# A fused token, attention and expert kernel: who takes the value product out of PSUM, and where the filler matmuls stand

### What is the reference?

```python
h = concat([silu(patches @ W1 + b1) @ W2 + b2, txt], axis=1)    # 64 x 81 x 256
# 1. causal attention, 16 heads of 16
q, k, v = split(layernorm(h) @ w_attn.T)
att = softmax(q @ k.T / 4 + alibi)
h = h + (att @ v) @ w_proj.T
# 2. mixture of attention heads: 8 experts of 128, two chosen per token, relative positions
src = layernorm(h);  xn = layernorm(src) * ln1_w + ln1_b
p = softmax(q2 @ k2.T + rel)
x = src + sum_e gate_e * (p_e @ v2) @ o_w[e]
# 3. mixture of 16 feed-forward experts, two chosen per token, all of them computed
xn = layernorm(x) * ln2_w + ln2_b
h = h + x + sum_e gate_e * (relu(xn @ w1[e] + b1[e]) @ w2[e] + b2[e])
```

### What does the change do?

In the first attention, ScalarE copies the value product and the row sums from PSUM to SBUF (`y_raw`); the scores of b+2 wait for this copy, and VectorE takes the reciprocal and the product from SBUF. A filler unit can be taken in halves of three matmuls: the unit that stood behind the scores of b+2 now stands half ahead of the value product and half behind it. The unit that followed the wait for the last sequence now precedes it. VectorE copies the second half of `nT`, and ScalarE the first. In the second attention VectorE takes the factors of b+1 before the maximum of b+2.

```diff
+        y_raw = qe_flat[:, (DC + 1) * GT:...]     # in SBUF room that is free in this stage
+        y_rec = qe_flat[:, (DC + 1) * GT + 4 * DC * T:...]
 # TensorE: fill() as a generator that yields after each half of a unit
+                def halves(gb):
+                    for kind, e in UNITS:
...
+                left = halves(gb) if do_b else iter(())
                 def fill(n):
+                    for _ in islice(left, 2 * n):
+                        pass
+                def half():
+                    for _ in islice(left, 1):
+                        pass
 # scores of b >= 2
-                        pe.wait_ge(y1_dve.sem, y1_dve.at(g, b - 1))
+                        pe.wait_ge(y1_act.sem, y1_act.at(g, b - 1))
 # the loop over the sequences
                     p1_transposes(b, (2,))
+                    half()
                     y1_product(b)
+                    half()
                     if b + 2 < NB:
                         s1_scores(b + 2)
-                    fill(1)
-
+
+                fill(1)
                 pe.wait_ge(y1_dve.sem, y1_dve.at(g, NB))
-                fill(1)
 # before the gate logits
-                pe.wait_ge(xnT_act.sem, xnT_act.at(g, 2))
+                pe.wait_ge(xnT_act.sem, xnT_act.at(g, 1))
+                pe.wait_ge(xnT_dve.sem, xnT_dve.at(g, 1))
 # ScalarE
+                def y1_out(b):
+                    act.wait_ge(y1_ps.sem, y1_ps.at(g, b + 1))
+                    if b >= 2:
+                        act.wait_ge(y1_dve.sem, y1_dve.at(g, b - 1))
+                    A_(y_raw[:, b % 2], pa[2 * (b % 2) + 1][:, 0:2 * DC * T].rearrange("p (k m t) -> p k m t", k=2, m=DC),
+                       ACT.Copy).then_inc(y1_act.sem, 1)
...
                     if b + 1 < NB:
-                        s1_soft(b + 1, (0, 1))
+                        s1_soft(b + 1, (0,))
+                    y1_out(b)
+                    if b + 1 < NB:
+                        s1_soft(b + 1, (1,))
                     fill(1)
 # VectorE
-                def y1_out(b):
-                    dve.wait_ge(y1_ps.sem, y1_ps.at(g, b + 1))
-                    y = pa[2 * (b % 2) + 1][:, 0:2 * DC * T].rearrange("p (k m t) -> p k m t", k=2, m=DC)
-                    step(g, V.reciprocal(y_rec[:, b % 2], y[:, 1]))
-                    V.tensor_tensor(yT[:, :, b * T:(b + 1) * T], y[:, 0], y_rec[:, b % 2], ALU.mult).then_inc(y1_dve.sem, 1)
+                def y1_norm(b):
+                    dve.wait_ge(y1_act.sem, y1_act.at(g, b + 1))
+                    step(g, V.reciprocal(y_rec[:, b % 2], y_raw[:, b % 2, 1]))
+                    V.tensor_tensor(yT[:, :, b * T:(b + 1) * T], y_raw[:, b % 2, 0], y_rec[:, b % 2], ALU.mult).then_inc(y1_dve.sem, 1)
...
                     fill(1)
-                    y1_out(b)
+                    y1_norm(b)
+                    fill(1)
                     if b + 2 < NB:
                         s1_bias(b + 2, (0, 1))
-                    fill(1)
...
                 fill(FILL_LN - 4)
+                dve.wait_ge(xnT_ps.sem, xnT_ps.at(g, 2))
+                V.tensor_scalar(nT[:, 1, :], pa[1][:, 0:GT], ln1[:, 0, 1:2], ln1[:, 1, 1:2], ALU.mult, ALU.add).then_inc(xnT_dve.sem, 1)
...
                     if b + 1 < NB:
                         s2_total(b + 1)
+                        s2_factor(b + 1)
                     if b + 2 < NB:
                         s2_top(b + 2)
-                    if b + 1 < NB:
-                        s2_factor(b + 1)
```

More of the change, by code:

```diff
@@ L178, in build @@
         gparts = sb("gparts", [TT, NT, 5, EF])
-        y_rec = ctxT[:].rearrange("p e t -> p (e t)")[:, 2 * NB * D:2 * NB * D + 2 * DC * T].rearrange("p (i m t) -> p i m t", i=2, m=DC)
+        y_raw = qe_flat[:, (DC + 1) * GT:(DC + 1) * GT + 2 * 2 * DC * T].rearrange("p (i k m t) -> p i k m t", i=2, k=2, m=DC)
+        y_rec = qe_flat[:, (DC + 1) * GT + 4 * DC * T:(DC + 1) * GT + 6 * DC * T].rearrange("p (i m t) -> p i m t", i=2, m=DC)
         gate_rows = ctxT[0:NB * NP].rearrange("p e t -> p (e t)")[:, EA * GT - PT:EA * GT]
@@ L277, in build @@
         p1T_act = signal("p1T_act", 3 * NB)
-        xnT_act = signal("xnT_act", 2)
+        xnT_act = signal("xnT_act")
+        xnT_dve = signal("xnT_dve")
+        y1_act = signal("y1_act", NB)
         qe_act = signal("qe_act", EA)
@@ L521, in body @@
             def body(g, do_b, do_next):
-                left = iter(UNITS if do_b else [])
-                gb = g - 1
                 ups = 0
-                def fill(n):
-                    nonlocal left, gb, ups
-                    for kind, e in islice(left, n):
+                def halves(gb):
+                    nonlocal ups
+                    for kind, e in UNITS:
                         if kind == "up":
@@ L545, in fill @@
                                           start=False, stop=(c == DC - 1))
-                            last.then_inc(up_ps.sem, 1)
-                            ups = e + 1
+                                if c == DC - 1:
+                                    last.then_inc(up_ps.sem, 1)
+                                    ups = e + 1
+                                yield
                         else:
@@ L558, in fill @@
                                           start=False, stop=False)
-                            last.then_inc(down_ps.sem, 1)
-                            if e == EF - 1:
-                                for m in range(DC):
+                                if m == DC - 1:
+                                    last.then_inc(down_ps.sem, 1)
+                                if e == EF - 1:
                                     mm(p_acc[m][:, 0:GT], b2_hi[:, m * 128:(m + 1) * 128], g2T[:, :],
@@ L565, in fill @@
                                        start=False, stop=True).then_inc(acc_ps.sem, 1)
+                                yield
+                gb = g - 1
+                left = halves(gb) if do_b else iter(())
+                def fill(n):
+                    for _ in islice(left, 2 * n):
[3 more added lines that the diff above has]
+                        pass
                 def gates_transposed(gb):
@@ L814, in body @@
                     gb = g
-                    left = iter(UNITS)
+                    left = halves(gb)
                     gates_transposed(gb)
@@ L942, in body @@
                 fill(FILL_LN)
[L943 to L948, removed]
+                act.wait_ge(xnT_ps.sem, xnT_ps.at(g, 1))
+                if not do_b:
+                    act.wait_ge(w_late.sem, W_LATE)
+                A_(nT[:, 0, :], pa[0][:, 0:GT], ACT.Identity, scale=ln1[:, 0, 0:1],
+                   bias=ln1[:, 1, 0:1]).then_inc(xnT_act.sem, 1)
                 fill(1)
```

### What does the profiler show before the change?

One profiled execution on the slowest core, in us unless ns is written; L12 is line 12 of the kernel. 1 busy time (PEld: TensorE's weight loads), 2 busy tenths in 40 slices (PEclk: granted clock), 3 DMA queues, 4 the chain that ended last, 5 costly groups with the idle time before them and its releaser, 6 DMA issues.

```text
span 2135.2 us, 40459 instructions
## 1 busy us (share of the span) xinstructions
PE 1895.8 (89%) x15072; PEld 1590.6 (74%) x15072; DVE 1175.6 (55%) x3011; ACT 764.8 (36%) x1649; POOL 340.0 (16%) x342
## 2 busy tenths in 40 slices
PE   5688998989999898998989899898998989899987
PEld 4566777777777787877877787777877777777767
DVE  3536564565646646464565546546554664656444
ACT  2133333334333343333334333333433334333332
POOL 1112110121202112020121202112120211211010
PEclk8589999989999999999999999999999999999897
DMA  3222311223122221311323131222312122231122
GB/s 109 75 68 61 92 44 46 82 64 89 43 70 61 72 77 47 104 44 52 84 67 87 46 94 37 69 77 72 89 42 81 53 70 77 67 94 28 46 74 57
DMA packets 154126, 144.74 MB, mean 68 GB/s; under 512 B 70753, under 2 KB 141802, under 8 KB 149866
## 3 DMA queue, kind: packets, MB, share of 16 engines
q1 hardware_dynamic: 152042, 136.84, 23.7%
q10 hardware_dynamic: 1920, 5.31, 0.7%
HBM read 109.60 MB, written 32.51 MB: 67 GB/s over the span
## 4 chain that ended last, share of the span: by engine, by line
PE 59%; issue 20%; DVE 12%; ACT 4%; DMA 2%; POOL 2%; SPq 1%; DVEq 0%; ACTq 0%; POOLq 0%
PE pa L715 7%; PE pa L699 7%; PE pa L602 5%; PE pa L615 4%; PE p_up L542 3%; PE p_acc L554 3%; DVE ctxT L1296 3%; PE pa L516 3%; PE p_up L543 3%; PE p_up L544 3%; PE pa L469 2%; PE pa L628 2%; PE pa L660 2%; PE p_acc L556 2%; PE p_acc L557 2%
## 5 line engine op out<-in xcount | busy, mean ns | idle before, releaser
L887 ACT ACTIVATE hid_hi<-gated 128x324 fp32r<-128x324 f32 x256 | 121.0, 473 | 462.5 <-PE p_acc L557 361.4
L1234 DVE SCALAR_TENSOR_TENSOR gated<-p_up,ff_b,gate 128x324 f32<-128x324 f32 x256 | 141.2, 552 | 113.7 <-PE p_up L544 104.7
L554 PE MATMUL p_acc<-hid_hi,w_hi 128*128 128x324 f32 x512 | 192.9, 377 | 2.0 <-DVE hid_lo L1202 2.0
L1076 POOL TENSOR_TENSOR scores_room<-scores_room,s2max 108x486 f32<-108x486 f32 x128 | 128.3, 1002 | 414.3 <-DVE s2max L1291 414.3
L542 PE MATMUL p_up<-xn_hi,w_hi 128*128 128x324 f32 x512 | 181.9, 355 | 9.6 <-DVE yT L1297 9.6
L774 PE MATMUL pa<-turns,ctxT 128*108 128x256 f32 x768 | 175.2, 381 | 0.5 <-ACT ctxT L981 0.5
L556 PE MATMUL p_acc<-hid_hi,w_lo 128*128 128x324 f32 x512 | 165.5, 323 | 0.0
L557 PE MATMUL p_acc<-hid_lo,w_hi 128*128 128x324 f32 x512 | 165.3, 323 | 0.0
L543 PE MATMUL p_up<-xn_hi,w_lo 128*128 128x324 f32 x512 | 165.1, 322 | 0.0
L602 PE MATMUL pa<-qeT,sr 64*108 64x81 f32 x1536 | 105.4, 286 | 66.4 <-DVE yT L1297 63.5
L544 PE MATMUL p_up<-xn_lo,w_hi 128*128 128x324 f32 x512 | 163.7, 320 | 0.0
(11 more groups left out here) (168 smaller groups left out, 3829.0 us busy)
## 6 DMA issues: line engine op xcount, KB each, us to landing
gate<-gate_scratch SPq DMA_DIRECT2D x224, 162.0 KB, 3.2
rel_scratch<-sr SPq DMA_DIRECT2D x64, 407.5 KB
turns<-moa_qw_in SPq DMA_DIRECT2D x16, 1024.0 KB, 6.3
turns<-moa_ow_in SPq DMA_DIRECT2D x16, 1024.0 KB, 4.8
xT<-x_in SPq DMA_DIRECT2D x16, 588.0 KB, 5.2
turns<-alibi_in SPq DMA_DIRECT2D x16, 410.1 KB
scores_room<-rel_scratch SPq DMA_DIRECT2D x128, 51.3 KB
out<-src ACTq DMA_DIRECT2D x16, 324.0 KB
```

Of the source, the lines that this page charges most:

```text
L554: mm(p_acc[m][:, 0:GT], w2_hi[:, e, cols], hid_hi[:, e % 2, :], start=(e == 0), stop=False)
L1234: V.scalar_tensor_tensor(gated[:, e % 2, :], p_up[e % 2][:, 0:GT], ff_b1[:, e:e + 1], gate[:, e % RING, :], ALU.add, ALU.mult).then_inc(hi ...
```

### How long did it take before?

| | |
|---|---|
| time, median of 3 runs | 2130.91 us (2127.17 to 2139.22) |
| profiled execution | 2137.02 us, span 2135.2 us |
| mean granted TensorE clock | 0.939 |
| busy, share of the span | PE 89%, DVE 55%, ACT 36%, POOL 16% |
| ScalarE copy of 128x324 out of PSUM (L981), mean | 443 ns |
| start to start of the filler matmuls, TensorE undisturbed | 0.15 us |
| one group's stretches, PE busy | first attention 28.83 of 35.60 us; up to the copies of `nT` 14.72 of 16.00 us; last part of the second attention 21.89 of 24.00 us |

### What was expected?

TensorE, busy 89% of the span, was taken as the engine that waits. Terms 52 + 28 - 5 + 28 + 8 = 111 us, 95 taken, plus 15 of clock: 2131 - 110 = about 2020 us, between 1985 and 2070.

### Faster or slower?

Change in run time: -6.0%.

The changed kernel took 2007.43 us (median of 4 runs, 1998.1 to 2008.09) against 2131.76 us: ratio 0.9402, 95% interval 0.9372 to 0.9431; the medians lie 124 us apart. The profiled execution took 2007.51 us, its span is 2005.7 us, the mean granted clock 0.965 instead of 0.939.

The account below looks back on a forecast made before the run.

Parts of the forecast that it names:

- The scores' wait: First attention, scores of b+2: ScalarE's copy and half a filler unit leave about 0.2 us per gap, 50 to 55 us gained.
- The value product's wait: First attention: the half unit ahead of the value product covers 0.45 us of each 0.63 us wait, about 28 us gained.
- The end of the first attention: Whole unit now ahead of the last wait, but normalisation there longer by a copy: some 5 us lost.
- The second attention: Factors of b+1 before maximum of b+2: the transposes' wait falls from 38.4 to about 10 us, counted as 28 us.
- The copies of the layer-normed halves: Two engines copying the two normalised halves save perhaps 0.5 of 1.2 us per group, 8 us of 19.5.
- The clock: Second attention's transposes run at half clock, 1.37 instead of 0.72 us; shorter gaps should give back some 15 us.
- a discount of 16 us for new gaps: Of 111 us of waits only 95 taken, since gaps closed in one place partly open in the next.
- The way to a slower kernel: ScalarE late to the copy, its exponential waiting for GpSimd: about a microsecond slip per sequence, about 2160 us; slower had 0.03.

### Why was the prediction right, and where it was not?

**The main cause.** The time fell because TensorE, the engine that bounds the first attention, idles less there and then runs less at half clock: a group's first attention takes 30.87 us instead of 37.95 us, which is 16 x 7.08 = 113 us of the 129.5 us between the profiled spans. Of the 113 us, 82 are idle time (122.1 to 39.8 us) and 31 are time of the same matmuls (485.1 to 454.1 us). The copy of the value product by ScalarE and the half units of filler make the whole gain as far as the runs resolve it: with these two and VectorE's filler step moved ahead of its bias, and without the new order of the second attention and the shared copies of the layer-normed halves, the kernel took 2011.46 us (ratio 0.9385, 0.9353 to 0.9417), the complete change 2007.43 us (0.9402, 0.9372 to 0.9431). Alone, the copy gave a ratio of 0.9684 and the half units 0.9589.

**The scores' wait: right.** The prediction had the copy of 0.44 us and a filler half of 0.45 us closing a gap that VectorE's 1.18 and 0.34 us had opened, 50 to 55 us gained. The wait fell from 63.5 to 5.8 us; short idle times at the same matmuls that no wait explains rose from 2.5 to 6.1 us, so 54 us are gained. Both are needed for it: the copy alone left 20.3 us of wait, the half units alone 43.6 us.

**The value product's wait: right.** 28 us forecast for the half unit ahead of it, 30 us measured (40.2 to 10.1 us).

**The end of the first attention, where the last normalisation comes a copy later: a loss of 5 us forecast, a gain of 3 us measured** (waits of 9.6 and 4.1 us before, 11.0 after). From the end of the last value product the normalised result is out half a microsecond later, but ahead of the wait stand now a half unit and a unit, where there was one unit.

**The second attention: this step failed.** The prediction had the wait of 38.4 us at the transposes falling to about 10 us when the factors are taken ahead of the maximum, 28 us gained. It fell to 4.3 us, and a wait of 31.7 us opened at the value product that follows: 3 us gained. The new order alone changed the time by a ratio of 0.9972 (0.9939 to 1.0006). The prediction followed VectorE's chain to the transposes and not on to ScalarE, which takes its instructions in order: the later maximum makes the exponential of the next sequence late, and the copy of the transposed probabilities stands behind it. With that copy put ahead of the exponential the new wait vanished, but about 18 us opened elsewhere, and the kernel took 1993.43 us against 2138.55 us before (ratio 0.9325, 0.9258 to 0.9393, which overlaps with that of the changed kernel), 12.4 us less span than the changed kernel. The size forecast for the transposes did not follow from the step that was named either: the maximum of 0.65 us taken away from 17 waits is 11 us, not 28 us. In the stretch with the wait of 2.11 us, the two products that make the factors also took 0.97 and 1.53 us beside GpSimd's subtractions before, and 0.17 and 0.67 us without them after: with the 0.65 us that is 2.31 us, enough to close it.

**The copies of the layer-normed halves: right in size, and small.** 8 us forecast, 7 us measured (19.5 to 12.2 us).

**A gain that was not forecast.** At a group's last normalisation the wait fell from 21.0 to 11.4 us. It belongs to the half units: 8.7 us with them alone, 22.6 us with the copy alone. The last unit now finishes the first accumulator's bias ahead of the second's matmuls, so ScalarE can start on the group's end earlier. With the half units alone VectorE's 48 instructions of this normalisation also take 554 ns on average instead of 697 ns, 7 us in all, as they run less beside GpSimd. This reason is read from the code and the rows and was not tried by itself.

**The clock: right that shorter gaps give some back, too small, and in part put in the wrong place.** 15 us were forecast, 26 us less busy time measured. The forecast took the half clock from transposes of the second attention. The gain came in the first one, 31 us less busy time, against 5 us more elsewhere; with the new order of the second attention alone the busy time did not fall (1895.8 to 1898.7 us). The copy alone shows how much hangs on the clock: in the first attention 29.5 us less idle time and 29.5 us less busy time, while time at half clock there fell from 139 to 62 us. The Trainium skill's page "TensorE: Matmul & The Clock Gate", section "HAM oscillation — how this bites in real kernels", prices time at half clock at one half of its length; by that rule these 77 us make an estimated 38 us. The same stretches show less than that, 29.5 us.

**The sum.** Terms of 111 us of waits, of which 95 were taken, and 15 of clock made 2020 us. Measured were 103 us of idle time and 26 of clock. The 25 us that the second attention failed to give were made up by the last normalisation (10 us), the end of the stage (8 us), the clock (11 us), and a discount of 16 us for new gaps that was not needed. So the time lay in the range partly by luck, because errors cancelled.

**The way to a slower kernel** that was named, ScalarE coming late to the copy behind its exponential, hardly occurred in the first attention: ahead of 62 of the 64 copies ScalarE sat idle until the row sums, the last matmuls of the value product, were there. The other two are in the first group, which has no filler: the copy at 60.14 us came right behind an exponential for which ScalarE had waited 6.82 us for GpSimd, and the scores behind it waited 5.3 us, nearly all of the 5.8 us that are left. The same mechanism took the forecast gain in the second attention.

### What carries over to other kernels?

When the bounding engine waits for a bank to be emptied, have an idle engine make a plain copy out of the bank, leave the slow arithmetic for later, and split independent work so finely that a piece of it fits the gap that remains. Parts that close the same gaps can overlap where the gain is clock: here their idle time added up and their clock did not, since either part alone gave back nearly all of it, so don't add gains measured apart. And follow a reordering to the end of the chain, through every queue that is taken in order: a wait that is removed at one instruction can stand again two instructions later.

### What did the runs show of the hardware that was not expected?

A gap can cost as much behind it as in it. In the first attention ScalarE's copy alone took 29.5 us out of TensorE's idle time and 29.5 us out of the time of the same matmuls, as the time at half clock fell from 139 to 62 us. It is no fixed price: with the half units alone it was 53.8 us of idle time and 31 us of the matmuls.

Some instructions of VectorE take longer when GpSimd works beside them, as in a group's last normalisation. After the change, timeline:

```profile
883.35 1.47 DVE L1180 TENSOR_SCALAR normed_room<-moa_x,meanvar,rstd 108x256 f32<-108x256 f32 x3
...
883.91 3.83 POOL L1095 TENSOR_TENSOR sr<-qeT,head_of 128x324 f32<-128x324 f32 x4 [0.60 <-ACT qeT L875]
```

Here GpSimd starts 0.56 us after it; before the change it started 0.17 us after it and the same three instructions took 1.88 us. Their mean is 697 ns before and 580 ns after, and the shortest takes 400 ns in both. In the trace before, the 5 of these 48 that no GpSimd instruction overlaps take 400 to 407 ns, and the 29 that lie wholly beside GpSimd's work 809 ns or more; the same operation on as many elements with `sr` as its output, never beside GpSimd, takes 405 to 415 ns in all 48 cases. Not every instruction is stretched: in the same trace the reciprocal of the second attention's sums takes 173 to 193 ns with GpSimd beside it or without. That the overlap is the cause is read from these rows and was not tried by itself.
